# Feed-forward output in three fp16 products, with its low halves made by GpSimd

## Chip, cores and metric

One Trainium2 chip, 8 cores, one launch. Cores 2b and 2b + 1 have image b of four, and each of them one half of the output's 128 channels. The metric is the device time of the slowest core in microseconds (us). Engines: PE is TensorE's matmul part, PEld its weight load, DVE VectorE, ACT ScalarE, POOL GpSimd, SP the engine that issues most DMAs.

## What is computed

Per image (128 channels, 64 x 64 pixels): a 7 x 7 windowed attention of 8 heads, then a token block on 4096 tokens of 128 features, then a long convolution over the tokens by Fourier sums and a mixture of matrices. The change is in the token block, cut to what matters:

```
t  = conv_attention(x) + x                      # tokens x 128
n  = layernorm(t);  a = cumprod(cos(n + theta)) per group of 8
x1 = layernorm(n + a)
q  = cos(phi) * cos(x1[:, :8])                  # 8 features of a token
y  = layernorm(x1 + relu(q @ w1.T + b1) @ w2.T + b2)   # hidden width 2048
t  = t + y
```

All results are float32.

## The kernel before

**Stages.** `prepare` (constants, input statistics, weights) ends in a barrier; `strips` does the attention and the token block for 8 strips of 512 tokens; `spectrum`, `channel_mix` and `inverse` do the convolution. Only the first two are edited.

**The strips.** Every engine has its own hand-written order of work and counts semaphores. Step i runs units u = 0 to 9. The attention of strip i goes through a scores matmul (L520), a masked row minimum on DVE (`dve_max`, L804), exp on ACT (L701), two transposes (L537), each followed by an ACT copy (L709), and the value matmuls (L552). In the same step run the middle of strip i - 1 (norms, cosine: `dve_mid1` to `dve_mid6`, `pool_cos`), the hidden layer of strip i - 2 and the end of strip i - 3 (`dve_fin1` to `dve_fin5`, `pool_choose`). Between unit 9 and the next unit 0 lies the projection (keys, queries, values), which is matmuls without a pause. After step 7 come three drain steps without attention.

**The hidden layer** has 16 tiles f of 128 units, two per unit u = 0 to 7. `pe_hidden` (L591) makes tile f in the one bank psH, `act_relu` (L732) writes it as fp32 to h, and only then may PE write psH again. `pe_output` (L604) multiplies it for the four token groups r by w2T[f] in fp32, which is 8 records of 128 columns; its calls are spread over units 4 to 8, the projection and units 0 to 2 of the next step.

**GpSimd** is strictly in order: the windows of x, three copies that pass the residual tile t0 on (t0m, t0g, t0f, L431), then the cosine of the middle as one run of 11 instructions (`pool_cos`), roots and the choice of channels. DVE takes up the cosine in unit 2 (`dve_mid3`, L843).

**Weights.** `prepare` transposes w2 (16 transposes, 4 ACT copies) and splits w1 in three bf16 parts (DVE), stacks and transposes it (16 matmuls, 4 ACT copies, L252). The first two strips also carry the filter work of `Filters`, slot 10i + u.

Of the kernel before, what the change touches and what calls it, by code (L numbers as in the profile page):

```python
# [19 lines left out]
P = 128  # L20
# [55 lines left out]
def prepare(nc, pers, tok, x, wq, wk, wv, rel_h, rel_w, phi_ffn, theta, w1, b1, w2, b2, g1, be1, g2, be2, sel):  # L76


    with ExitStack() as ctx:
# [24 lines left out]
        w1_in = sb("tw_w1", [P, FT, NQB + 1])  # L104
        b1_in = sb("tw_b1", [FT, P])
        rest = [sb(f"tw_rest{n}", [P, FT, NQB + 1]) for n in range(2)]
        part = [sb(f"tw_part{n}", [P, FT, NQB + 1], BF16) for n in range(3)]
        stack = sb("tw_stack", [P, FT, NST, NQB + 1], BF16)
        w2_in = sb("tw_w2", [P, FT, P])
# [3 lines left out]
        psW = [ctx.enter_context(nc.psum_tensor(f"tw_ps{n}", [P, 4, P], F32)) for n in range(6)]  # L113
# [3 lines left out]
        rows_in, w1_s, w2_s = sem("tw_rows_in"), sem("tw_w1_in"), sem("tw_w2_in")  # L117
# [4 lines left out]
        stacked, turned = sem("tw_stacked"), sem("tw_turned")  # L122
# [4 lines left out]
        def _(sp):  # L127
# [4 lines left out]
            sp.dma_start(w2_in[:], w2.rearrange("e (k f) -> e k f", f=P)).then_inc(w2_s, 16)  # L132
# [3 lines left out]
            for n in range(2):  # L136
                sp.dma_start(pers["half"][:, n:n + 1], sel[EH * n, 0:1].partition_broadcast(P)).then_inc(rows_in, 16)

# [41 lines left out]
        def _(pe):  # L180
# [17 lines left out]
            pe.wait_ge(w1_s, 32)  # L198
            pe.transpose(psW[4][:, 0, 0:FT], b1_in[:], pers["ident"][0:FT, 0:FT]).then_inc(turned, 1)
            pe.wait_ge(w2_s, 16)  # L200
            for k in range(FT):
                mm = pe.transpose(psW[k // 4][:, k % 4, :], w2_in[:, k, :], pers["ident"][:])
            mm.then_inc(turned, 1)
            pe.wait_ge(stacked, 1)
            for k in range(FT):
                if k == 8:
                    pe.wait_ge(by_act, 4)
                mm = pe.matmul(psW[(4 + k // 4) % 6][0:KST, k % 4, :], stack[:, k].rearrange("p n q -> p (n q)"),
                               pers["identb"][:], start=True, stop=True)
                if k % 4 == 3:  # L210
                    mm.then_inc(turned, 1)

        @block.scalar
        def _(act):
# [6 lines left out]
            act.dma_start(b1_in[:], b1.rearrange("(k p) -> k p", p=P)).then_inc(w1_s, 16)  # L221
            act.dma_start(w1_in[:, :, 0:NQB], w1.rearrange("(k p) q -> p k q", p=P)).then_inc(w1_s, 16)
# [24 lines left out]
            act.wait_ge(turned, 2)  # L247
            for n in range(4):
                act.copy(tok["w2T"][:, 4 * n:4 * n + 4, :], psW[n][:]).then_inc(by_act, 1)
            for n in range(4):  # L250
                act.wait_ge(turned, n + 3)
                act.copy(tok["w1s"][:, 512 * n:512 * n + 512].rearrange("p (k f) -> p k f", f=P),  # L252
                         psW[(4 + n) % 6][0:KST, :, :]).then_inc(by_act, 1)
            act.wait_ge(by_act, 10)

        @block.vector
        def _(v):
# [58 lines left out]
            v.wait_ge(w1_s, 32)  # L316
            v.wait_ge(turned, 1)
            ch.link(v.tensor_copy(w1_in[:, :, NQB], psW[4][:, 0, 0:FT]))
            three_parts(v, ch, w1_in[:], [t[:] for t in rest], [t[:] for t in part])
            for n, w in enumerate(W_PARTS):  # L320
                ins = v.tensor_copy(stack[:, :, n, :], part[w][:])
            ins.then_inc(stacked, 1)
# [29 lines left out]
def strips(nc, pers, tok, keep, spectral, yv, x, u_dram, t_dram):  # L352
# [3 lines left out]
    with ExitStack() as ctx:  # L356
# [3 lines left out]
        def sem(name):  # L360
# [18 lines left out]
        t0, t0m, t0g = (sb("st_" + n, [P, NPAIR, P]) for n in ("t0", "t0m", "t0g"))  # L379
        n0, arg, turns, c, x1 = (sb("st_" + n, [P, NPAIR, P]) for n in ("n0", "arg", "turns", "c", "x1"))  # L380

        late = sb("st_late", [P, 5, STOK])
        y, tfin, x1b, t0f = (late[:, n].rearrange("p (r c) -> p r c", r=NPAIR) for n in range(4))
        tt_sb, chosen = late[:, 4], late[:, 3].rearrange("p (r h e) -> p r h e", r=NPAIR, h=2)
# [9 lines left out]
        h = sb("st_h", [P, FT, STOK])  # L394
# [6 lines left out]
        filters = Filters(nc, ctx, keep, h[:].rearrange("p f t -> p (f t)"), late[:].rearrange("p n t -> p (n t)"), (psF, psH))  # L401
# [60 lines left out]
        def pe_project(pe, i, ffn, fin):  # L462
# [29 lines left out]
            for w in range(2 * 2 * NPAIR):  # L492
# [7 lines left out]
                if w % 4 == 3:  # L500
                    mm.then_inc(S["v_ready"], 1)
# [56 lines left out]
        def pe_back(pe, k, att):  # L558
# [7 lines left out]
            for r in range(NPAIR):  # L566
                mm = pe.transpose(psT[0:EH, r * P:(r + 1) * P], chosen[:, r, 0, :], pers["ident"][:])
            mm.then_inc(S["tt_ready"], 1)

        def pe_qt(pe, k, att, i=None):  # L570
# [9 lines left out]
            mm.then_inc(S["qt_ready"], 1)  # L580

        def pe_hidden(pe, k, u, n):

            if n:
                pe.wait_ge(S["relu_even"], 8 * k + u + 1)
            elif u:
# [535 lines left out]
KF = 16  # L1122
# [891 lines left out]
```

## Time and profile before

| | |
|---|---|
| median of 3 runs | 992.21 us (991.55 to 996.34) |
| profiled execution | 995.38 us; span of its slowest core, core 2, 993.7 us; its other cores 982.9 to 991.0 |
| busy of the span | PE 83%, PEld 68%, DVE 64%, ACT 52%, POOL 50% |
| strips with drain | 39.5 to 664.4 us of the span |
| channel mix | 690 to 963.5 us |

How to read it: the rows below come from core 2. In the views by stretch a row is start:end, length, then busy time (x instructions) of PE, PEld, DVE, ACT and POOL, the granted clock of PE (1.00 is 2.4 GHz, 0.50 is 1.2 GHz), the DMA share and GB/s. In timelines a row is start, duration, engine, line, operation, names out<-in, shapes, count, and in brackets the idle time before it and what ended it. A matmul's duration includes its way through the array, so rates are taken from start to start.

### The profile page before, as it was taken

The page shows a single profiled execution, that of the slowest core. Times are in us where ns is not written, and L with a number is a line of the kernel's source. Part 1 is how long each engine was busy: PE and PEld are TensorE (multiplying, and loading weights), DVE is VectorE, ACT ScalarE, POOL GpSimd, SP SyncE. Part 2 cuts the span into 40 slices and gives each one's busy share as a digit, 9 for nine tenths or more (in the row PEclk, how much of TensorE's full clock was granted, in tenths as well). Part 3 has the DMA queues.
Part 4 walks back from the last instruction along what each step waited for, and adds up shares of the span by engine and source line. Part 5 has one row for each costly group of instructions (what it writes and reads, how often), then busy time and mean ns, then how long its engine had stood idle before and what let it go on. Part 6 is the DMA issues. An engine that isn't in the chain of part 4 may idle for free. (4 is left out here: it accounts for less than half of the span.)

```text
span 993.7 us, 25615 instructions; the slowest of 8 cores (982.9 to 993.7 us)
## 1 busy us (share of the span) xinstructions
PE 826.0 (83%) x10080; PEld 672.5 (68%) x10080; DVE 639.5 (64%) x2188; ACT 513.4 (52%) x1205; POOL 501.5 (50%) x631
## 2 busy tenths in 40 slices
PE   0688969999999899998999886907998998989854
PEld 0466746757878577686786654707888888888754
DVE  3447485252466663665645735434999999999982
ACT  2354344365473755637546431204777777777740
POOL 4110152243625537245273363220999999999970
PEclk9775755659999899799997877957999999999996
DMA  6252140000001001010000000016000100000002
GB/s 152 78 144 45 43 60 12 1 2 13 1 2 29 1 3 28 1 28 1 2 18 1 8 11 6 20 31 209 15 12 8 13 7 13 8 11 9 10 10 49
DMA packets 45048, 27.62 MB, mean 28 GB/s; under 512 B 31344, under 2 KB 40704, under 8 KB 44416
## 3 DMA queue, kind: packets, MB, share of 16 engines
q1 hardware_dynamic: 41936, 25.18, 11.2%
q8 instruction: 80, 1.31, 0.5%
q10 hardware_dynamic: 2992, 0.80, 0.5%
q14 instruction: 40, 0.33, 0.1%
HBM read 19.10 MB, written 4.78 MB: 24 GB/s over the span
## 5 line engine op out<-in xcount | busy, mean ns | idle before, releaser
L1814 DVE SCALAR_TENSOR_TENSOR cm_A<-cm_ring,s_V,cm_A 128x256 f32<-128x256 f32 x336 | 160.1, 476 | 0.6
L604 PE MATMUL st_psF<-k_w2T,st_h 128*128 128x128 f32 x1024 | 156.3, 304 | 0.5 <-DVE st_late L879 0.5
L1814 DVE SCALAR_TENSOR_TENSOR cm_B<-cm_ring,s_V,cm_B 128x256 f32<-128x256 f32 x320 | 152.3, 476 | 0.0
L604 PEld LDWEIGHTS st_psF<-k_w2T,st_h 128*128 128x128 f32 x1024 | 136.7, 210 | 20.9 <-issue 19.9
L804 DVE CUSTOM_DVE_ANT_0 st_Sm<-st_psS,k_mask 128x196 f32<-128x196 f32 x256 | 77.0, 356 | 93.1 <-PE st_psS L520 85.2
L709 ACT COPY st_PT<-st_psT 98x512 f32<-98x512 f32 x128 | 74.9, 585 | 111.2 <-PE st_psT L537 111.0
L1870 POOL TENSOR_TENSOR cm_PA<-cm_PA,cm_ZA 128x512 f32<-128x512 f32 x80 | 102.1, 1277 | 52.2 <-ACT cm_ZB L1751 52.2
L537 PE MATMUL st_psT<-k_ident,st_Pr 128*98 128x128 f32 x512 | 100.8, 331 | 18.9 <-ACT st_PT L709 15.4
L1663 PE MATMUL cm_ring<-s_mhl,cm_X1hi 128*128 128x128 f16 (+1 forms) x1152 | 102.6, 218 | 14.7 <-DVE cm_B L1814 13.5
L1663 PE MATMUL cm_ring<-s_mhl,cm_X0hi 128*128 128x128 f16 (+1 forms) x1152 | 102.8, 219 | 12.1 <-DVE cm_B L1814 11.3
L701 ACT ACTIVATE st_Pr<-st_Sm,st_nmax 128x196 f32<-128x196 f32 x256 | 96.3, 449 | 14.1 <-DVE st_nmax L804 14.0
L1870 POOL TENSOR_TENSOR cm_PB<-cm_PB,cm_ZB 128x512 f32<-128x512 f32 x80 | 102.5, 1281 | 0.0
L1663 PEld LDWEIGHTS cm_ring<-s_mhl,cm_X1hi 128*128 128x128 f16 x1152 | 85.9, 98 | 23.4 <-DVE cm_B L1814 22.1
L1751 ACT ACTIVATE cm_ZA<-cm_ring,s_V 128x256 f32<-128x256 f32 x160 | 76.2, 476 | 48.0 <-PE cm_ring L1663 48.0
L537 PEld LDWEIGHTS st_psT<-k_ident,st_Pr 128*98 128x98 f32 x512 | 65.0, 151 | 52.8 <-issue 39.1
L1663 PEld LDWEIGHTS cm_ring<-s_mhl,cm_X0hi 128*128 128x128 f16 x1152 | 87.2, 99 | 19.4 <-DVE cm_B L1814 18.2
L1663 PE MATMUL cm_ring<-s_mhl,cm_X0lo 128*128 128x128 f16 (+1 forms) x576 | 98.3, 219 | 0.0
L1663 PE MATMUL cm_ring<-s_mhl,cm_X1lo 128*128 128x128 f16 (+1 forms) x576 | 97.8, 218 | 0.0
L732 ACT ACTIVATE st_h<-st_psH 128x512 f32<-128x512 f32 x128 | 75.6, 591 | 36.8 <-PE st_psH L591 36.7
L552 PEld LDWEIGHTS st_psO<-st_V,st_PT 98*64 98x64 f32 x2048 | 80.5, 161 | 18.1 <-issue 15.9
L552 PE MATMUL st_psO<-st_V,st_PT 98*64 98x17 f32 x2048 | 86.9, 229 | 0.0
L1751 ACT ACTIVATE cm_ZB<-cm_ring,s_V 128x256 f32<-128x256 f32 x160 | 76.2, 476 | 0.0
(322 smaller groups left out, 1506.1 us busy)
## 6 DMA issues: line engine op xcount, KB each, us to landing
pr_x<-in_x_dram SPq DMA_DIRECT2D x4, 512.0 KB, 10.3
st_strip<-in_x_dram SPq DMA_DIRECT2D x8, 256.0 KB, 3.4
s_f<-table_f SPq DMA_DIRECT2D x1, 2048.0 KB, 9.9
st_h<-in_L_ffn_M_phi_plus_dram SPq DMA_DIRECT2D x16, 128.0 KB, 3.1
st_h<-n_L_ffn_M_phi_minus_dram SPq DMA_DIRECT2D x16, 128.0 KB, 3.3
u_dram<-st_uhl SPq DMA_DIRECT2D x64, 32.0 KB
fw_u<-u_dram SPq DMA_DIRECT2D x8, 256.0 KB, 6.8
s_f2g<-table_f SPq DMA_DIRECT2D x1, 2048.0 KB, 13.9
```

The source lines that it names most:

```text
L537: mm = pe.transpose(psT[0:HALF, (2 * n + hf) * P:(2 * n + hf + 1) * P], Pr[u % 2][:, 2 * part + n, HALF * hf:HALF * hf + HALF], pers["iden ...
L552: mm = pe.matmul(psO[64 * q:64 * q + 64, (HC + 1) * g:(HC + 1) * (g + 1)], PT[s][:, 2 * j + hf, 64 * q:64 * q + 64], V[:, 2 * (2 * r + q) ...
L604: mm = pe.matmul(psF[:, r * P:(r + 1) * P], h[:, f, r * P:(r + 1) * P], tok["w2T"][:, f, :], start=(f == 0 and r == 0), stop=(f == FT - 1) ...
L701: ins = act.activation(Pr[s][:, j, :], Sm[s][:, j, :], ACT.Exp, scale=-1.0, bias=nmax[s][:, j:j + 1])
L709: act.copy(PT[u % 2][:, 4 * part:4 * part + 4, :].rearrange("p w c -> p (w c)"), psT[0:HALF, :])\
L732: act.activation(h[:, 2 * u + n, :], psH[:], ACT.Relu).then_inc(S[("relu_even", "relu_odd")[n]], 1)
L804: ins = v.tensor_tensor_reduce(Sm[s][:, j, :], psS[j][:, 0:KEYS], pers["mask"][:], -1.0, 3.0e38, ALU.add, ALU.min, nmax[s][:, j:j + 1])
L1663: mm = pe.matmul(out[:, 2 * q + v, 0:EH * n], X[blk % 2][hx][:, q ^ r, v].rearrange("d j b -> d (j b)"), mhl[:, hm, r, k:k + n, :].rearran ...
L1751: ins = act.activation(t[:, i, :].rearrange("p (s e) -> p s e", s=4), term(ring[g % NRING][:], i), ACT.Copy, scale=V[:, v, r, blk, k + i:k ...
L1814: v.scalar_tensor_tensor(out=sums(s), in0=term(z, i), scalar=value, in1=so_far, op0=ALU.mult, op1=ALU.add).then_inc(d_summed, 1)
L1870: pool.tensor_tensor(s[:], s[:], z[:], ALU.add).then_inc(p_summed, 1)
```

## The change

- h becomes fp16 in two halves. ACT reads psH twice: once to write the high half, once to write the fp32 tile into one of three buffers that lie where the filters' phi was; `pool_low` subtracts one from the other and writes the low half. The second ACT pass is the one that frees psH, and `act_relu` of tile f waits until the low half of tile f - 3 is done.
- w2T becomes two fp16 halves, scaled; `pe_output` makes three products (high x high, high x low, low x high) per r, so 12 matmuls of 128 columns; `dve_fin1` scales the sum back.
- GpSimd's cosine is cut in three parts with low halves between; the four t0 tiles are used in turn, so the three copies go.
- `dve_mid3` and `dve_mid4` move from unit 2 to unit 3, `dve_mid4c` from 3 to 4.
- The work on w1 and w2 leaves `prepare` and runs in step 0: a chain on DVE ahead of the first `dve_max`, w2's transposes ahead of those of x, w1's in units 1 to 4, and w2's split on DVE in unit 4.
- The drain steps use the four psS banks for hidden tiles, and GpSimd's drain is one list.

```diff
         def act_relu(act, k, u, n, drain=False):
             act.wait_ge(S["h_ready"], FT * k + 2 * u + n + 1)
-            wait(act, "ffn_done", FT * (k - 1) + 2 * u + n + 1)
+            f = 2 * u + n
+            wait(act, "h_lo", FT * k + f + 1 - NFULL)
...
-            act.activation(h[:, 2 * u + n, :], psH[:], ACT.Relu).then_inc(S[("relu_even", "relu_odd")[n]], 1)
+            full, bank = h_full[(FT * k + f) % NFULL], psS[f % 4] if drain else psH
+            wait(act, "ffn_done", FT * (k - 1) + f + 1)
+            act.activation(h[:, 0, f, :], bank[:], ACT.Relu).then_inc(S["h_hi"], 1)
+            act.activation(full, bank[:], ACT.Relu).then_inc(S[("relu_even", "relu_odd")[n]], 1)
...
-            pe.wait_ge(S[("relu_even", "relu_odd")[f % 2]], 8 * k + f // 2 + 1)
+            pe.wait_ge(S["h_lo"], FT * k + f + 1)
             for r in range(NPAIR):
-                mm = pe.matmul(psF[:, r * P:(r + 1) * P], h[:, f, r * P:(r + 1) * P], tok["w2T"][:, f, :],
-                               start=(f == 0 and r == 0), stop=(f == FT - 1), skip_group_check=True)
+                for m, (hh, hw) in enumerate(((0, 0), (0, 1), (1, 0))):
+                    mm = pe.matmul(psF[:, r * P:(r + 1) * P], h[:, hh, f, r * P:(r + 1) * P], tok["w2T"][:, hw, f, :],
...
+        def pool_low(pool, k, f):
+            pool.wait_ge(S["h_hi"], FT * k + f + 1)
+            pool.wait_ge(S[("relu_even", "relu_odd")[f % 2]], 8 * k + f // 2 + 1)
+            pool.tensor_tensor(h[:, 1, f, :], h_full[(FT * k + f) % NFULL], h[:, 0, f, :], ALU.subtract).then_inc(S["h_lo"], 1)
...
+        LOW_AT = [[f for f in (2 * u - 1, 2 * u) if 0 <= f < FT] for u in range(10)]
+        def pool_step(pool, roots, i, mid=True, ffn=True, fin=True, more=True):
+            pool_windows(pool, i)
+            if mid:
+                pool_mid_root(pool, roots, i - 1, 0)
+            for u in range(10):
+                if mid and u == 0:
+                    pool_cos_a(pool, roots, arg[:], turns[:], c[:], 2 * i - 1)
+                if mid and u == 1:
+                    pool_cos_b(pool, roots, turns[:], c[:])
+                if mid and u == 2:
+                    pool_cos_c(pool, roots, turns[:], c[:])
+                if ffn:
+                    for f in LOW_AT[u]:
+                        pool_low(pool, i - 2, f)
+                if mid and u == 3:
+                    pool_mid_root(pool, roots, i - 1, 1)
+                if mid and u == 5:
+                    pool_phase_cos(pool, roots, i - 1)
+                if fin and u == 5:
+                    pool_fin_root(pool, roots, i - 3, 0)
+                if fin and u == 8:
+                    pool_fin_root(pool, roots, i - 3, 1)
+            if fin:
+                pool_choose(pool, i - 3)
...
+        def pool_drain(pool, roots):
+            a, b, c_ = NSTRIP - 3, NSTRIP - 2, NSTRIP - 1
+            pool_mid_root(pool, roots, c_, 0)
+            pool_cos_a(pool, roots, arg[:], turns[:], c[:], 2 * c_ + 1)
+            pool_lows(pool, b, range(0, 2))
+            pool_cos_b(pool, roots, turns[:], c[:])
+            pool_lows(pool, b, range(2, 5))
+            pool_cos_c(pool, roots, turns[:], c[:])
+            pool_lows(pool, b, range(5, 11))
+            pool_mid_root(pool, roots, c_, 1)
+            pool_lows(pool, b, range(11, 14))
+            pool_phase_cos(pool, roots, c_)
...
+        if u == 4:
+            v.wait_ge(S["mx_spread"], 1)
...
+            v.tensor_scalar(self.tok["w2T"][:, 0], self.w2h, mx[:, 2:3], None, ALU.mult).then_inc(S["split"], 1)
+            v.wait_ge(S["split"], 1)
+            v.scalar_tensor_tensor(out=self.tok["w2T"][:, 1], in0=self.w2h, scalar=mx[:, 2:3], in1=self.tok["w2T"][:, 0],
```

## Rows read from the trace of the kernel before

**Rows 1.** The page's busy tenths and granted clock in 40 slices.

```profile
PE   0688969999999899998999886907998998989854
...
PEclk9775755659999899799997877957999999999996
```

**Rows 2.** Busy time by stretch; columns as told in the section on the profile.

```profile
56.90:104.00 47.10, 39.20 (x517) 27.97 (x518) 31.95 (x150) 22.60 (x54) 3.01 (x9) 0.53 0.30 65
...
387.10:452.40 65.30, 61.78 (x700) 47.74 (x702) 37.22 (x164) 35.77 (x78) 29.88 (x45) 0.92 0.05 12
452.40:514.70 62.30, 59.06 (x701) 45.88 (x703) 37.19 (x164) 35.82 (x78) 29.86 (x45) 0.97 0.04 8
...
563.90:605.30 41.40, 27.68 (x128) 20.08 (x128) 20.18 (x69) 10.61 (x18) 21.84 (x30) 0.72 0.05 10
605.30:645.40 40.10, 37.52 (x243) 30.66 (x244) 19.43 (x62) 10.61 (x18) 10.63 (x14) 0.87 0.07 16
```

**Rows 3.** One unit of a steady step (u = 6), timeline of PE and ACT.

```profile
352.50 0.59 PE L520 MATMUL st_psS<-st_K,st_Q 32*64 32x196 f32 x16
...
353.70 0.59 ACT L709 COPY st_PT<-st_psT 98x512 f32<-98x512 f32 x1 [1.10 <-PE st_psT L537]
353.91 1.16 PE L604 MATMUL st_psF<-k_w2T,st_h 128*128 128x128 f32 x8
354.18 0.60 ACT L732 ACTIVATE st_h<-st_psH 128x512 f32<-128x512 f32 x1
354.91 0.60 PE L537 MATMUL st_psT<-k_ident,st_Pr 128*98 128x128 f32 x4
...
357.43 0.58 ACT L732 ACTIVATE st_h<-st_psH 128x512 f32<-128x512 f32 x1
357.91 0.59 PE L520 MATMUL st_psS<-st_K,st_Q 32*64 32x196 f32 x16
```

**Rows 4.** fp16 matmuls of 128 columns in the channel mix, PE timeline.

```profile
762.11 0.28 PE L1663 MATMUL cm_ring<-s_mhl,cm_X0hi 128*128 128x128 f16 x2
...
762.28 0.28 PE L1663 MATMUL cm_ring<-s_mhl,cm_X0hi 128*128 128x128 f16 x2
```

**Rows 5.** Groups of instructions by line: count, busy, mean ns, idle before.

```profile
L604 PE MATMUL st_psF<-k_w2T,st_h 128*128 128x128 f32 x1024 | 156.3, 304 | 0.5 <-DVE st_late L879 0.5
...
L1870 POOL TENSOR_TENSOR cm_PB<-cm_PB,cm_ZB 128x512 f32<-128x512 f32 x80 | 102.5, 1281 | 0.0
...
L431 POOL TENSOR_TENSOR st_t0m<-st_t,st_one 128x512 f32<-128x512 f32 x8 | 8.5, 1063 | 91.8 <-DVE st_t L820 91.5
```

**Rows 6.** The cosine on POOL in a steady step: first, last of 11; then the root.

```profile
320.66 1.04 POOL L1017 TENSOR_TENSOR st_turns<-st_arg 128x512 f32<-128x512 f32 x1 [4.33 <-DVE st_arg L789]
...
333.79 0.62 POOL L1024 TENSOR_SCALAR st_c<-st_c 128x512 f32<-128x512 f32 x1
...
339.16 1.04 POOL L1012 TENSOR_TENSOR st_vm<-st_vm,st_power 128x4 f32<-128x4 f32 x1
```

**Rows 7.** End of prepare and first row minimum, timeline.

```profile
33.54 0.26 DVE L315 TENSOR_SCALAR k_mask<-pr_wtmp 128x196 f32<-128x196 f32 x1
...
37.03 2.03 ACT L252 CAST k_w1s<-tw_ps 54x512 bf16<-54x512 f32 x4 [5.56 <-PE tw_ps L208]
...
39.50 1.28 ACT L1100 ACT_TABLE_LOAD   x1 [0.45 <-PEq L79]
...
57.71 0.36 DVE L804 CUSTOM_DVE_ANT_0 st_Sm<-st_psS,k_mask 128x196 f32<-128x196 f32 x1 [17.68 <-PE st_psS L520]
```

**Rows 8.** Step 1, units 3 and 4, timeline.

```profile
134.68 0.96 PE L520 MATMUL st_psS<-st_K,st_Q 32*64 32x196 f32 x16
...
136.80 2.15 DVE L843 TENSOR_TENSOR st_c<-st_c 128x64 f32<-128x64 f32 x7 [3.31 <-POOL st_c L1024]
...
142.59 2.55 DVE L1426 TENSOR_REDUCE fi_mx<-st_h 128x1 f32<-128x2304 f32 x1
...
146.32 0.96 PE L520 MATMUL st_psS<-st_K,st_Q 32*64 32x196 f32 x16 [0.75 <-DVE st_nmax L804]
```

More of the change, by code:

```diff
@@ L103, in prepare @@
         ph = sb("pr_ph", [P, 3, NQB])
[L104 to L109, printed above, removed]
         th = sb("tw_th", [P, NQB])
@@ L245, in _ @@
             ins.then_inc(by_act, 1)
[L247 to L254, printed above, removed]
+            act.wait_ge(by_act, 2)
         @block.vector
@@ L580, in pe_qt, with pe_hidden @@
             mm.then_inc(S["qt_ready"], 1)
-        def pe_hidden(pe, k, u, n):
+        def pe_hidden(pe, k, u, n, drain=False):
+            if drain:
+                f = 2 * u + n
+                pe.wait_ge(S["qt_copied"], k + 1)
+                if k == NSTRIP - 2 and f < 4:
+                    pe.wait_ge(S["scores_read"], 16 * NSTRIP)
+                else:
+                    at = 8 * k * 2 + f - 4
+                    pe.wait_ge(S[("relu_even", "relu_odd")[f % 2]], at // 2 + 1)
+                pe.matmul(psS[f % 4][:], tok["w1s"][:, P * f:P * f + P], tok["qT"][:], start=True, stop=True)\
+                    .then_inc(S["h_ready"], 1)
+                return
             if n:
@@ L643, in pe_step @@
                     filters.pe(pe, 10 * i + u)
+                if i == 0:
+                    weights.pe(pe, u)
             if fin:
@@ L935, in dve_step @@
                     dve_max(v, i, u)
-                if u == 2 and mid:
-                    dve_mid3(v, mch, i - 1)
-                    dve_mid4(v, mch, i - 1)
                 if u == 3:
@@ new lines, in pool_lows @@
+        def pool_lows(pool, k, fs):
+            for f in fs:
+                pool_low(pool, k, f)
+        def pool_drain(pool, roots):
[10 more added lines that the diff above has]
+            pool_phase_cos(pool, roots, c_)
+            pool_lows(pool, b, range(14, FT))
+            pool_fin_root(pool, roots, a, 0)
+            pool_lows(pool, c_, range(0, 4))
+            pool_choose(pool, a)
+            pool_lows(pool, c_, range(4, 6))
+            pool_fin_root(pool, roots, a, 1)
+            pool_lows(pool, c_, range(6, 10))
+            pool_fin_root(pool, roots, b, 0)
+            pool_lows(pool, c_, range(10, 14))
+            pool_choose(pool, b)
+            pool_lows(pool, c_, range(14, FT))
+            pool_fin_root(pool, roots, b, 1)
+            pool_fin_root(pool, roots, c_, 0)
+            pool_choose(pool, c_)
+            pool_fin_root(pool, roots, c_, 1)
@@ L1078, in _ @@
             sp_load(sp, 0)
+            weights.load(sp, w1, b1)
             filters.load(sp, *spectral)
@@ L1118, in _ @@
             pool.wait_ge(S["one"], 1)
-            run(pool, lambda eng, i, **parts: pool_step(eng, roots, i, **parts), lambda eng, i, **parts: pool_step(eng, roots, i, att=False, more=False, **parts))
+            run(pool, lambda eng, i, **parts: pool_step(eng, roots, i, **parts), lambda eng, i, **parts: None)
+            pool_drain(pool, roots)
 KF = 16
```

248 lines of the change are left out of this document (165 added, 83 removed).

## The prediction

> **What bounds the kernel now.** I read the page's slices first: from slice 5 to 22 PE shows 8 or 9 tenths nearly everywhere and its clock is mostly full, with dips [rows 1]. Then the stretches: a steady step takes 62.3 us, PE is busy for 59.06 of it, ACT for 35.82 and POOL for 29.86 [rows 2]. A busy PE counts each matmul's way through the array, so I looked at one unit: 5.41 us from scores to scores, and every PE instruction starts as the one before has streamed out [rows 3]. So units 5 to 8 and the projection are bound by PE. Units 1 to 4 are not: there DVE waits for POOL's cosine (the last of its 11 instructions ends at 334.41, 13.75 us after the first began [rows 6]) and holds up the row minimum. Steps 0 and 1 are latency chains at a low clock (0.53 from 56.9 to 104 [rows 2]). In the first drain step PE is busy for 27.68 of 41.40 us and POOL for 21.84: the chain through the cosine sets its end; in the second PE is busy for 37.52 of 40.10 [rows 2]. Behind the strips nothing changes. The edit must be judged in six places.
>
> **Prices.** *fp32 output tile.* 8 records; the transpose behind it starts 1.00 us after it (353.91 to 354.91 [rows 3]). *Three fp16 products.* In the channel mix three matmuls with a weight load each take 0.17 us (762.11 to 762.28 [rows 4]), 57 ns each, so 12 take 0.68; with the 0.1 us that the fp32 tile has over its own streaming (8 x 107 ns at 2.4 GHz leave 0.14 of 1.00) I take 0.78. A tile saves 0.22 us at full clock, at most 0.32; at 1.2 GHz both double, 0.45. There are 1024 / 8 = 128 tiles [rows 5]: 28 us if PE were the bound everywhere. *Second ACT pass.* Pass after pass on ACT starts 0.48 us later (353.70 to 354.18 [rows 3]): 16 x 0.48 = 7.7 us per step. *Low half on POOL.* The trace has no subtract of an fp16 tile there. Two different inputs cost 1.28 us [rows 5], one input read twice 1.04 [rows 6]; I take 1.28, since two tiles are read, 1.04 as the low end, and 1.6 as the high one (a quarter more, for the mixed types, a guess at what no row shows). 16 tiles: 20.5 us per step. The three copies that go give 3 x 1.06 = 3.2 back [rows 5]. POOL goes from 29.9 to 47 us of some 60: not over the length of the step, but it is in order.
>
> The Trainium skill, "GPSIMD Engine Reference", § 3.1, puts a two-input elementwise operation at about 2.6 cycles per element, an estimate of 1.11 us for 512; the rows show 1.28, and by 1.11 the 32 low halves of the drain would cost 5 us less.
>
> **Prepare and step 0.** The barrier is now at 39.50, 0.45 after ACT's last w1 copy; DVE's last part without the weights ends about 34.3 (mask done at 33.80, two small operations of 0.5 together) [rows 7]. So -4.7 us. The work comes back in step 0. PE gets 16 transposes ahead of the x transposes, in four groups that wait for DVE from the third on: 2.5 us. DVE then reduces 128 x 2048, which by the reduction of 2304 columns in 2.55 us [rows 8] is 2.3 us, ahead of the first row minimum. Before, that began at 57.71 after 17.68 us of idling [rows 7], so the chain on w1 (some 4 us) is hidden there if its two loads are in by 47; they are issued at about 35.5, and my guess is 4 to 8 us for 2048 tiny pieces each. The first minimum then starts at about 56.7: 3.7 of the 4.7 us are given back. In unit 4 DVE gets the split of w2: one pass of 2048 columns at half, one at full cost, 1.2 + 2.3, and four small ones: 4.3 us, of which the exp behind it can absorb 2.5. Four transpose groups and four ACT copies of 0.5 us add about 1 us in a chain of 5.6 us per unit. So +3 (1.5 to 6) there, and -4.7 + 3.7 + 3 = **+2 us** (0 to +6) in all.
>
> **Step 1.** From the scores of unit 3 to those of unit 4 it takes 11.64 us (134.68 to 146.32) where the spacing of the score groups of other units is 5.6 to 6.1. DVE sat 3.31 us for the cosine, then did the middle and the filters' reduction before the next minimum [rows 8]. With `dve_mid3` a unit later the reduction goes first and the minimum of unit 3 in between, and the cosine comes 1.1 us sooner without the copy. This hole closes to about a normal unit: **-5 us** (-3 to -6.5).
>
> **Steps 2 to 7.** The hard part is units 0 to 4, with T the start of the scores of unit 0; the times before are starts in the timeline of step 4 (T = 323.69), those after are this walk with the prices above. POOL does cos_a (4.7 us) before T, then waits for relu of tile 0 (T + 2.1), low 0 (1.3), cos_b (5.9), low 1 and 2 (to T + 11.9), cos_c (3.1), low 3 (T + 16.3), low 4 (T + 17.6). ACT's relu of tile 4 needs low 1 (T + 10.6, before the change at T + 8.5), that of tile 6 needs low 3: T + 16.3 against T + 13.0. Behind the waiting relu on ACT are the second transposes' copy and the exp, and for these wait PE and then DVE. `dve_mid3` starts at T + 15 against T + 10.7, but no minimum is behind it as before, which held exp of unit 3 back to T + 15.7; now it starts at T + 17.9. The middle root comes after low 6, at T + 21.6, and the minimum of unit 5 at T + 25.3: exp of unit 5 starts at T + 27.4 against T + 27.1 in step 4 (and about T + 25.8 in steps without a dip of the clock). So the first half of a step loses 0.3 to 1.6 us. Then PE is the bound: 7 tiles to unit 8 and 5 in the projection, 12 x 0.22 = 2.6 us gained. Is ACT in the way there? Its loop (transpose, copy, exp, relu twice, hidden tile, output tile, transpose) is 0.63 + 0.49 + 1.40 + 1.06 + 0.38 + 0.78 = 4.74 us, PE's unit 5.41 - 0.44 = 4.97: no, by little. And the longer idle in units 2 to 4 can cost clock: the step with a mean clock of 0.92 takes 65.3 us, the one with 0.97 takes 62.3 [rows 2], so 6.5 us more at half clock cost 3.0. I put 0.8 us per step for that. Net -0.9 us per step (-3.5 to +4), for five steps **-4.5**; step 2 has only the eight early tiles but no end of a strip: **-1**.
>
> **Drain.** First drain step: the chain is DVE norms, root, cosine, middle, root, phase cosine. `pool_drain` lays 2 + 3 low halves into the cosine (6.4 us), 6 ahead of the middle root (7.7, of which DVE's 4.3 us cover part: 3.4), 3 ahead of the phase cosine (3.9 against 3.1 of DVE: 0.8); without the copy -1.2. So +9.4 us, and ACT's relus stand meanwhile, because they need the low halves. Second drain step: before, 37.5 of 40.1 us were PE [rows 2]. Now POOL has 18 low halves (23), 4 roots (5.4), 2 choices (3.7): 32 us to the last low half, by my walk along its list it ends at 644.3 on the old scale where the last output tile ended at 645.3. So the second step gives the 9.4 us back: **0** (-8 with low halves at 1.04, +10 with 1.6).
>
> **Sum.** 2 - 5 - 1 - 4.5 + 0 = -8.5 us. The profiled execution took 995.38 us for a span of 993.7 (1.7 outside it); -8.5 gives 986.9 for that one. It lies 3.2 above the median of three runs, so for the median I say 992.2 - 8.5 = **983.7 us**.
>
> **Rivals.**
> *A, PE-bound throughout.* Low halves at 1.04 and a POOL that keeps up: units 0 to 4 lose nothing, all 16 tiles gain 0.22 to 0.32 us (3.5 to 5 per step), the drain gains 8. 2 - 5 - 3 - 5 x 2.6 - 6 = -25: 967. For it: POOL's sum of 47 us leaves room. Against: it stands in line behind 14 us of cosine just where the relus want it.
> *B, the relus wait for the low halves, and the clock falls (slower).* In units 1 to 4 ACT waits for POOL, PE idles, and its clock stays at 1.2 GHz into the PE-bound part, as from 57 to 104 us [rows 1, 2]. Price: 0.45 us per us at half clock (3.0 / 6.5). It decides once the half-clocked part grows by over 7 us per step; at 12 us more it costs 5.4 and turns the step from -1.7 to +3.7: 6 x 3.7 + 5 in the drain - 3 = +24: 1016. For it: PE's outputs shrink from 2048 to 1536 columns each, and steps without outputs ran at half clock. Against: from unit 5 on PE is as dense as before.
> *C, low halves of 1.6 us.* POOL has 52 us, its waits come to 9: the step is bound by POOL at 62 to 63, the drain +10: 2 - 5 + 3 + 10 = +10: 1002.
> *D, no gain on PE.* If three fp16 products take as long as the fp32 tile, the 12 x 0.22 per step go: -8.5 + 5 x 2.6 = +4.5: 997. The dense rows at 57 ns speak against it, though they share weight loads' timing with nothing else.
>
> The Trainium skill, "TensorE: Matmul & The Clock Gate", § Back-to-back issue gap, gives some 81 ns for a stream of load and matmul of 128 columns; 12 of these would be an estimate of 0.97 us, which is rival D. The row of the channel mix shows 57 ns with a load each.
>
> **How the numbers follow.** Chances: forecast 0.45, A 0.14, B 0.17, C 0.12, D 0.06, the rest 0.06 for a wait I have not seen (slower). A measurement here tells about 0.5%, so faster means below 987.2 and slower above 997.2. The forecast's own spread (974 to 992) puts 0.36 below and 0.09 between; A is faster; D and a third of C are no change; B, two thirds of C and the rest are slower. Together faster 0.50, same 0.19, slower 0.31. The range reaches from A's 966 over C to 1010, which leaves out the dearer half of B.
>
> **What would show it.** The fp16 group at about 0.75 us per tile, start to start; 128 low halves on POOL near 1.28; the barrier near 34.8; the 11.64 us hole gone; unit spacing of 5.0 in units 5 to 7; ACT's relus of tiles 4 to 6 waiting for POOL in units 2 and 3; the first drain step 9 us longer and the second shorter. The forecast is wrong if low halves cost other than 1.2 to 1.4, if the mean clock of the steady steps falls below 0.9, or if step 0 gives back more than prepare saves by over 6 us.

## The result, and the profile after

The changed kernel takes 1063.2 us (median of 4 runs, 1060.1 to 1067.1) against 991.9 us of the kernel before beside it: a ratio of 1.071, 95% interval 1.066 to 1.076. It is **71 us slower**, where 8.5 us less was forecast and 1010 us was the upper end. Any kernel here has some executions in which the cores of one die run a few per cent slower; the ratios below leave these out. The profiled execution took 1067.07 us for a span of 1065.3 us, 71.6 us over the span before.

The page's slices of the changed kernel, the lines that answer to [rows 1]:

```profile
PE   1678889889899899898898994590899999898864
...
PEclk9965856667869668678678555575788899999996
```

PE is about as busy as before, but its granted clock stands mostly at 5 to 8 tenths through the strips. Busy time by stretch of the changed kernel, core 2 (stretch, length, busy time of PE, PEld, DVE, ACT, POOL, granted clock, DMA share, GB/s), the lines that answer to [rows 2]: units 0 to 7 of step 0, steps 4 and 5, the two drain steps.

```profile
54.60:101.00 46.40, 37.77 (x498) 26.86 (x498) 35.17 (x153) 23.38 (x54) 3.17 (x9) 0.54 0.34 72
342.10:419.80 77.70, 70.43 (x760) 51.99 (x761) 43.14 (x164) 43.62 (x94) 45.17 (x57) 0.73 0.04 10
419.80:493.50 73.70, 68.87 (x760) 51.13 (x760) 43.38 (x164) 43.65 (x94) 45.24 (x57) 0.73 0.05 11
630.00:682.20 52.20, 24.73 (x176) 16.04 (x174) 27.30 (x65) 18.37 (x34) 36.65 (x42) 0.56 0.04 8
682.20:719.70 37.50, 34.30 (x350) 26.49 (x351) 23.13 (x54) 18.41 (x34) 27.03 (x28) 0.69 0.05 12
```

Step 4 took 63.4 us before and takes 77.7 us, step 5 took 65.3 and takes 73.7. PE's busy time in a step rose by 7 to 10 us though its work shrank, and its clock fell from 0.95 and 0.92 to 0.73. DVE's busy time rose from 37.2 to 43.1 us although it got no new work in a step. Placed by score groups and output tiles of core 2 ("the last unit" of a step is from here on the start of its last scores, those of unit 7), the 71.6 us lie so: up to the start of step 2 -1.8 (199.1 before, 197.3 after), from there to the last unit of step 7 +62.9 (352.8, 415.7), from that unit to the last output tile +13.2 (93.2, 106.4), behind it -2.7.

One caution on core 2: from 390 us on, its clock between the dips to 0.50 is 0.81 and not 1.00 (last section). Cores 6 and 7 show no 0.81. Core 7 still has a span of 1057.3 us at a mean clock of 0.79, and needs 408.4 us from step 2 to the last unit, so this level is not what makes the kernel slow; at most some 8 us of the profiled execution can be its doing.

Groups of instructions by line of the changed kernel (out, in, shapes, count, busy us, mean ns, idle before and who ended it), beside [rows 5]:

```profile
L1016 POOL TENSOR_TENSOR st_h<-fi_phis,st_h 128x512 f16<-128x512 f32 x128 | 148.3, 1178 | 74.3 <-ACT fi_phis L731 73.5
...
L597 PE MATMUL st_psF<-k_w2T,st_h 128*128 128x128 f16 x1536 | 141.7, 264 | 2.5 <-DVE st_late L880 2.5
...
L730 ACT ACTIVATE st_h<-st_psH 128x512 f16<-128x512 f32 x96 | 56.7, 590 | 12.8 <-PE st_psH L583 10.5 <-POOL st_h L1016 1.9
...
L781 DVE TENSOR_SCALAR st_late<-st_late,st_mvf,st_vf 128x128 f32<-128x128 f32 x64 | 37.5, 645 | 19.8 <-POOL st_vf L1022 19.8
L781 DVE TENSOR_SCALAR st_early<-st_early,st_mvm,st_vm 128x128 f32<-128x128 f32 x32 | 27.0, 903 | 2.5 <-POOL st_vm L1022 1.7
...
L771 DVE BATCH_NORM_STATS2 st_stf<-st_late 128x6 f32<-128x128 f32 x64 | 13.9, 279 | 0.3
```

A low half takes 1.18 us. In the steps the relus hardly wait for them (1.9 us in all). But DVE's norm scales went up, while the statistics of the same norms stay at 279 ns. Their groups in the kernel before:

```profile
L780 DVE TENSOR_SCALAR st_late<-st_late,st_mvf,st_vf 128x128 f32<-128x128 f32 x64 | 25.2, 455 | 10.8 <-POOL st_vf L1012 10.8
...
L780 DVE TENSOR_SCALAR st_n<-st_arg,st_mvm,st_vm 128x128 f32<-128x128 f32 x32 | 8.9, 343 | 1.7 <-POOL st_vm L1012 1.5
```

So 343 ns became 903 and 455 became 645. To see why, DVE and POOL in unit 5 of step 4 of the changed kernel, timeline:

```profile
369.56 3.38 POOL L1016 TENSOR_TENSOR st_h<-fi_phis,st_h 128x512 f16<-128x512 f32 x3
369.74 3.54 DVE L781 TENSOR_SCALAR st_early<-st_early,st_mvm,st_vm 128x128 f32<-128x128 f32 x4
...
373.18 1.15 POOL L1016 TENSOR_TENSOR st_h<-fi_phis,st_h 128x512 f16<-128x512 f32 x1 [0.23 <-ACT fi_phis L731]
373.32 1.56 DVE L858 TENSOR_TENSOR st_early<-st_early,k_g 128x512 f32<-128x512 f32 x1
...
376.62 0.36 DVE L805 CUSTOM_DVE_ANT_0 st_Sm<-st_psS,k_mask 128x196 f32<-128x196 f32 x1
```

Four norm scales take as long as the three low halves beside them, and the multiplication by g1 runs until 0.55 us past the next one. The next row minimum starts 6.9 us after the first norm scale. Row minima, whose scores come from PSUM, are 0.36 us as before.

### The profile page after: what moved, and what is told of

Read it like the earlier page. It is cut to its first block and busy times, and to the rows that moved or that the text cites. A ratio compares the mean times of both kernels' runs of the same rounds, so it can differ in the third digit from the quotient of the medians.

```text
span 1065.3 us, 27037 instructions; the slowest of 8 cores (1044.7 to 1065.3 us)
## 1 busy us (share of the span) xinstructions
PE 877.6 (82%) x10594; PEld 702.5 (66%) x10594; DVE 699.1 (66%) x2205; ACT 574.7 (54%) x1329; POOL 622.7 (58%) x735
## 5 line engine op out<-in xcount | busy, mean ns | idle before, releaser
L1016 POOL TENSOR_TENSOR st_h<-fi_phis,st_h 128x512 f16<-128x512 f32 x128 | 148.3, 1178 | 74.3 <-ACT fi_phis L731 73.5
L597 PE MATMUL st_psF<-k_w2T,st_h 128*128 128x128 f16 x1536 | 141.7, 264 | 2.5 <-DVE st_late L880 2.5
L597 PEld LDWEIGHTS st_psF<-k_w2T,st_h 128*128 128x128 f16 x1536 | 122.7, 122 | 30.5 <-issue 21.4
L518 PE MATMUL st_psT<-k_ident,st_Pr 128*98 128x128 f32 x512 | 117.7, 373 | 19.2 <-ACT st_PT L704 16.9
L1839 PE MATMUL cm_ring<-s_mhl,cm_X0hi 128*128 128x128 f16 (+1 forms) x1152 | 108.0, 226 | 7.7 <-DVE cm_B L1990 7.2
L518 PEld LDWEIGHTS st_psT<-k_ident,st_Pr 128*98 128x98 f32 x512 | 73.6, 171 | 56.8 <-issue 36.0
L533 PEld LDWEIGHTS st_psO<-st_V,st_PT 98*64 98x64 f32 x2048 | 93.9, 184 | 20.7 <-issue 19.8
L1839 PE MATMUL cm_ring<-s_mhl,cm_X0lo 128*128 128x128 f16 (+1 forms) x576 | 104.1, 226 | 0.0
L1839 PE MATMUL cm_ring<-s_mhl,cm_X1lo 128*128 128x128 f16 (+1 forms) x576 | 103.0, 224 | 0.0
L533 PE MATMUL st_psO<-st_V,st_PT 98*64 98x17 f32 x2048 | 100.4, 244 | 0.0
## 6 DMA issues: line engine op xcount, KB each, us to landing
s_f2g<-table_f SPq DMA_DIRECT2D x1, 2048.0 KB, 13.2
```

The costliest lines, as they stand in the source:

```text
L518: mm = pe.transpose(psT[0:HALF, (2 * n + hf) * P:(2 * n + hf + 1) * P], Pr[u % 2][:, 2 * part + n, HALF * hf:HALF * hf + HALF], pers["iden ...
L533: mm = pe.matmul(psO[64 * q:64 * q + 64, (HC + 1) * g:(HC + 1) * (g + 1)], PT[s][:, 2 * j + hf, 64 * q:64 * q + 64], V[:, 2 * (2 * r + q) ...
L597: mm = pe.matmul(psF[:, r * P:(r + 1) * P], h[:, hh, f, r * P:(r + 1) * P], tok["w2T"][:, hw, f, :], start=(f == 0 and r == 0 and m == 0), ...
L1016: pool.tensor_tensor(h[:, 1, f, :], h_full[(FT * k + f) % NFULL], h[:, 0, f, :], ALU.subtract).then_inc(S["h_lo"], 1)
L1839: mm = pe.matmul(out[:, 2 * q + v, 0:EH * n], X[blk % 2][hx][:, q ^ r, v].rearrange("d j b -> d (j b)"), mhl[:, hm, r, k:k + n, :].rearran ...
```

## Experiments

Ratios are to the kernel before on the same chip, with 95% intervals; 0.01 is 9.9 us. Unless a diff says otherwise the base is the changed kernel.

**1. The moved parts alone.** One relu pass into fp32, one fp32 product, w2 scaled into one fp32 tile:

```diff
-            for m, (hh, hw) in enumerate(((0, 0), (0, 1), (1, 0))):
-                mm = pe.matmul(psF[...], h[:, hh, f, ...], tok["w2T"][:, hw, f, :], ...)
+            mm = pe.matmul(psF[...], h32[:, f, ...], w32[:, f, :], ...)
-            act.activation(h[:, 0, f, :], bank[:], ACT.Relu).then_inc(S["h_hi"], 1)
-            act.activation(full, bank[:], ACT.Relu)...
+            act.activation(h32[:, f, :], bank[:], ACT.Relu)...
-                        pool_low(pool, i - 2, f)
```

> The changed kernel with the feed-forward output as one fp32 product again, one relu pass of ScalarE and no low halves; the weights in the first strip, the four t0 tiles, the later cosine series and the drain's other banks stay. It computes the reference. Two theories of the 71 us: the fp16 products lower TensorE's clock by themselves (P), or the second relu pass and the low halves lengthen the units and the clock follows (H). Both expect the time of the kernel before or a little less, 984 to 993 us, clock 0.86 to 0.90 on all cores. Third theory, the moved parts cost (M: later cosine series, drain banks): over 1010 us.

Measured: 1.0034 (1.0015 to 1.0054). The moved parts together cost 3 us; theory M falls.

**2. Helpers kept, fp32 product.** As 1, but with the second pass, and

```diff
-            pool.tensor_tensor(h[:, 1, f, :], h_full[...], h[:, 0, f, :], ALU.subtract)...
+            pool.tensor_tensor(h_full[...], h_full[...], h32[:, f, :], ALU.subtract)...
```

> The changed kernel with both relu passes and a subtraction of 512 columns on GpSimd for every tile, with all their waits, but the output as one fp32 product (it waits for GpSimd's subtraction as the fp16 products do; the subtraction's result is not used). It computes the reference. P (the fp16 products lower the clock by themselves) expects it near the kernel before: 990 to 1005 us, clock 0.85 or more. H (the helpers lengthen the units, the clock follows) expects little change from the changed kernel: over 1045 us, clock 0.80 or less. In between, 1005 to 1045 us, the two share it.

Measured: 1.068 (1.064 to 1.072), clock 0.84 to 0.86. The whole loss is there without one fp16 product. Beside full helpers the fp16 products are worth next to nothing (1.068 against 1.071).

**3. Low half of 4 columns.**

```diff
-            pool.tensor_tensor(h[:, 1, f, :], h_full[...], h[:, 0, f, :], ALU.subtract)
+            pool.tensor_tensor(h[:, 1, f, 0:4], h_full[...][:, 0:4], h[:, 0, f, 0:4], ALU.subtract)
-                for m, (hh, hw) in enumerate(((0, 0), (0, 1), (1, 0))):
+                for m, (hh, hw) in enumerate(((0, 0), (0, 1), (0, 0))):
```

> The changed kernel with GpSimd's low half cut to 4 of 512 columns and the third product taking the high half again; waits, both relu passes and 12 fp16 matmuls of 128 columns for a tile stay. It leaves out the low half of the hidden layer. If GpSimd's 1.18 us per tile, or its slowing of VectorE beside it, is what lengthens the units: under 1015 us and VectorE's first-norm scale back from 0.90 to 0.35 us. P expects over 1045 us, clock still under 0.80. The second relu pass as the cause expects 1045 us or more as well, with the norm scale back at 0.35 us.

Measured: 1.0057 (1.0043 to 1.0071). Groups of this kernel, core 2:

```profile
L781 DVE TENSOR_SCALAR st_late<-st_late,st_mvf,st_vf 128x128 f32<-128x128 f32 x64 | 21.6, 398 | 14.8 <-POOL st_vf L1022 14.8
...
L781 DVE TENSOR_SCALAR st_early<-st_early,st_mvm,st_vm 128x128 f32<-128x128 f32 x32 | 8.9, 343 | 2.5 <-POOL st_vm L1022 1.7
```

The same place in its step 4, timeline:

```profile
350.99 0.35 POOL L1016 TENSOR_TENSOR st_h<-fi_phis,st_h 128x4 f16<-128x4 f32 x2
351.17 1.11 DVE L781 TENSOR_SCALAR st_early<-st_early,st_mvm,st_vm 128x128 f32<-128x128 f32 x4
352.32 0.69 DVE L858 TENSOR_TENSOR st_early<-st_early,k_g 128x512 f32<-128x512 f32 x1
...
354.76 0.36 DVE L805 CUSTOM_DVE_ANT_0 st_Sm<-st_psS,k_mask 128x196 f32<-128x196 f32 x1
```

The low halves are worth 65 us. The row minimum now comes 3.6 us behind the first norm scale, not 6.9.

**4. A fourth product.**

```diff
-                for m, (hh, hw) in enumerate(((0, 0), (0, 1), (1, 0))):
+                for m, (hh, hw) in enumerate(((0, 0), (0, 1), (1, 0), (1, 1))):
```

> The changed kernel with a fourth fp16 product (low half by low half): 16 matmuls of 128 columns for a tile in place of 12, nothing else. It computes the reference. H expects it slower: 4 x 0.06 us x 128 tiles is 29 us at the full clock and up to 55 us at the lower one, so 1085 to 1115 us. P, if it is the lighter load of TensorE that lowers the clock, expects a higher clock (over 0.80) and 1045 us or less.

Measured: 1.060 (1.055 to 1.065), clock 0.84 to 0.86 in place of 0.74 to 0.82. Neither expectation holds: with a third more work on the tile the kernel is 1% faster and the clock higher, but P's 1045 us is not reached. Part of the difference in clock is the level of 0.81, which this run's profile shows on no core. On cores 6 and 7, which do not show it in the changed kernel either, the mean clock still goes from 0.82 and 0.79 to 0.86 and 0.85, and the span from 1044.7 and 1057.3 to 1039.8 and 1044.4 us. So the lighter tile seems to cost clock, about as much as it saves; it is not the 71 us.

**5. No wait for the low half.** From 2:

```diff
-            pe.wait_ge(S["h_lo"], FT * k + f + 1)
+            pe.wait_ge(S[("relu_even", "relu_odd")[f % 2]], 8 * k + f // 2 + 1)
```

> The fp32 products with both relu passes and GpSimd's subtractions (1062 us), but an output tile waits for its relu alone, not for the subtraction. It computes the reference. Theory W: output tiles that wait for low halves hold TensorE, so the time falls to near the kernel without low halves, 1000 to 1015 us. Theory L: VectorE's instructions are blocked while GpSimd's subtraction runs (norm scale 0.90 to 1.07 us in place of 0.34), VectorE is late with the row minima, TensorE gets holes and its clock falls: the time stays over 1050 us and the norm scale over 0.9 us.

Measured: 1.065 (1.060 to 1.070). W falls: PE's output tiles do not need the low half in time. ScalarE's relu of a tile still waits in this run for the low half three tiles back; in the steps of the changed kernel that wait is the 1.9 us above. What is left for the steps is that the low half harms by running.

**6. Half a low half.** As 3, with 256 columns:

> The changed kernel with a low half of 256 of the 512 columns, the third product taking the high half again; it leaves out the low half of the hidden layer. With 4 columns the time was 1000 us, with 512 it is 1063. L: the price follows the time that GpSimd's subtractions take (0.6 us each in place of 1.18), 1020 to 1040 us, norm scale between 0.34 and 0.90 us. W: only what outlasts the slack of several units counts, so under 1008 us.

Measured: 1.015 (1.010 to 1.021), 1010 us, below what L expected and just above W's 1008. The norm scale is at 485 ns (norm one) and 508, the subtraction at 699. The first 256 columns cost 10 us, the second 256 more than 50: the cost is not in proportion. My reading, which no run here isolates: late minima cost little until they let the clock fall.

**7. Next to no helpers.** As 3, and the second relu pass cut too:

```diff
-            act.activation(full, bank[:], ACT.Relu)
+            act.activation(full[:, 0:4], bank[:, 0:4], ACT.Relu)
```

> The changed kernel with low half and second relu pass cut to 4 columns each, the third product taking the high half again: the three fp16 products with next to no helpers; it leaves out the low half. It prices the second pass against the kernel with 4-column low halves (1000 us), and the fp16 products against the one with fp32 products and one pass (996.5 us). If the second pass costs 0.5 to 1 us in each early unit: 985 to 993 us. If the lighter fp16 tile brings nothing, or lowers the clock: 995 to 1000 us. If it brings 0.22 us for 12 tiles in every step as forecast: 975 to 985 us.

Measured: 0.972 (0.968 to 0.977), 967.4 us. Three fp16 products in place of one fp32 gain 31 us against 1 (1.0034 - 0.9721), more than I expected; the second pass costs 33 us (1.0057 - 0.9721). By stretch, step 4 up to its last unit in 3 and then in 7:

```profile
326.93:365.61 38.68, 31.84 (x431) 21.41 (x431) 20.49 (x104) 30.12 (x68) 16.07 (x35) 0.82 0.01 2
```

```profile
319.05:352.97 33.92, 29.05 (x431) 19.53 (x431) 20.52 (x104) 24.69 (x68) 16.93 (x35) 0.90 0.01 2
```

The changed kernel takes 44.34 us for this stretch at a clock of 0.69. The second pass is paid twice. It delays the first four units of the step by 2.0 us at full clock in both kernels. Then the last two units before the last scores take 8.56 and 6.31 us at clocks of 0.50 and 0.72 in 3, and 7.34 and 4.79 us at 0.60 and 1.00 in 7.

**8. Norm scale in another form.**

```diff
-                                        ALU.subtract, ALU.mult))
+                                        ALU.subtract, ALU.mult, accum_out=norm_sum[:, r:r + 1]))
```

> The changed kernel, with every norm scale of VectorE also writing its sum over the row (one more read of an accumulator each, 0.08 us); nothing else. The norm scale is the instruction that GpSimd's low halves lengthen most (0.34 to 0.90 us). L as a matter of the port form (the Trainium skill, SBUF: State Buffer, on the shared port pair, holds that a tensor_scalar which also writes its accumulator does not use the pair): the norm scale returns to 0.35 us plus the read, VectorE gains up to 24 us of busy time in the strips, and the time falls to 1035 to 1055 us. If VectorE is slowed in another way, or its lateness does not set the time: norm scale still near 0.9 us, or the time within 1% of 1063 us.

Measured: 1.043 (1.041 to 1.046), 27 us under the changed kernel. In this form the instruction writes other values than the norm's, so only its time counts. Groups of this kernel:

```profile
L782 DVE TENSOR_SCALAR_CACHE_REDUCE st_late<-st_late,st_mvf,st_vf 128x128 f32<-128x128 f32 x64 | 22.1, 401 | 19.2 <-POOL st_vf L1023 19.2
...
L782 DVE TENSOR_SCALAR_CACHE_REDUCE st_early<-st_early,st_mvm,st_vm 128x128 f32<-128x128 f32 x32 | 11.1, 403 | 2.6 <-POOL st_vm L1023 2.6
```

Both are at 0.40 us with the low halves running beside them as before; the multiplication by g1, a form with two SBUF inputs, still takes 1.15 us against 0.69 in 3. So the blocking belongs to the form of DVE's instruction, not to DVE as a whole. The Trainium skill, "SBUF — State Buffer", § Who interferes with whom, says this as a rule: GpSimd works through VectorE's second port pair; a VectorE instruction uses that pair when it has two SBUF inputs, or one in a two-port mode (a tensor_scalar may enter it, but not the form that writes its accumulator); whichever engine starts first has the pair for its whole instruction, and the other waits. The rows here agree, with the norm scales at 401 and 403 ns in this form, statistics at 279 ns and row minima at 356. How much of the other 38 us that the low halves cost is blocking of the two-input forms, and how much the waiting of other work for GpSimd, no run here separates.

**9. Low half by VectorE.** In the steps only; the last two strips' stay on GpSimd:

```diff
                 if att and u < 8:
                     dve_max(v, i, u)
+                if ffn and k_low(i):
+                    for f in [f for f in (2 * u - 2, 2 * u - 1) if 0 <= f < FT]:
+                        dve_low(v, i - 2, f)
```

> The changed kernel with the low halves of the six strips inside the steady steps taken by VectorE, behind each unit's row minima (0.8 to 0.9 us each, some 13 us per step), those of the last two strips still by GpSimd. It computes the reference. L: nothing blocks VectorE, its busy time per step goes from some 38 to 51 of 65 us: 1005 to 1035 us, norm scale back at 0.34 us. If VectorE's own 13 us per step weigh as much as the blocking: 1040 to 1070 us.

Measured: 1.035 (1.030 to 1.040). They take 741 ns each. From the start of step 2 to the last unit core 2 needs 374.5 us, as the kernel of 3 does (374.6), though DVE does 11 us more in a step (48.5 against 37.3 us in step 4). What is left lies behind the last unit: 103.0 us to the last output tile against 79.6 in 3.

**10. Low half straight from the bank.** As 9, without a second pass:

```diff
+            v.scalar_tensor_tensor(out=h[:, 1, f, :], in0=psH[:], scalar=0.0, in1=h[:, 0, f, :],
+                                   op0=ALU.max, op1=ALU.subtract).then_inc(S["h_lo"], 1)
```

> The changed kernel; in the six strips inside the steady steps ScalarE makes one pass, and VectorE takes the low half straight from the PSUM bank, max(bank, 0) minus the high half, some 0.75 us each; the next hidden tile waits for it. The last two strips stay as they are. It computes the reference. From the kernel without helpers (967 us): VectorE's 12 us per step add what its 13 us added before (29 us), and the bank's wait for VectorE's queue some 0 to 3 us per step: 985 to 1015 us. If the hidden tiles' wait for VectorE in its long units takes more than the second relu pass gave, over 1029 us.

Measured: 1.078 (1.075 to 1.081), slower than the changed kernel. Waits of this kernel (who, for whom, us, times, longest):

```profile
PEld st_psH L581 <- DVE st_h L1027: 74.5, 59, 5.0
DVE st_h L1027 <- ACT st_h L730: 60.1, 52, 3.4
PE st_psH L581 <- DVE st_h L1027: 57.2, 52, 4.6
```

There is one bank for hidden tiles, and its release now stands in DVE's queue.

**11. The series back in the third unit.** `dve_mid3` and `dve_mid4` in unit 2, `dve_mid4c` in unit 3, as in the kernel before. On 1 (`fp32_series_early`), on the changed kernel (`series_early`) and on 7 (`one_pass_early`):

> The fp32 kernel with the weights in the first strip, four t0 tiles and the drain's banks (996.5 us), with the cosine series and its statistics back in the third unit of a step, as in the kernel before. It computes the reference. If the later series is what lengthened its steady steps (64.9 us against 63.1 us in the mean): 984 to 990 us, under the kernel before. If not: 993 to 998 us.

Measured: **0.984** (0.981 to 0.987), 977 us: the fastest complete kernel here, 16 us under the kernel before. By stretch, step 4 up to its last unit:

```profile
327.98:358.69 30.71, 28.87 (x399) 20.47 (x399) 20.53 (x104) 24.09 (x55) 12.23 (x21) 1.00 0.01 2
```

The clock is whole, and DVE waits for POOL's cosine 4.7 us in all, where it waited 24.5 us in the kernel before. The later series cost 19 us (1.0034 - 0.984).

> The changed kernel with the cosine series and its statistics back in the third unit of a step. It computes the reference. If the later place costs what it costs the fp32 kernel (17.7 us): 1040 to 1050 us. If GpSimd's cosine, now behind low halves in its queue, comes late for the third unit, so that the later place was a remedy: 1060 to 1075 us.

Measured: 1.047 (1.043 to 1.050), 24 us under the changed kernel. Yet the remedy theory sees something: here DVE meets low halves with all seven products of the series (two SBUF inputs each). Timeline, DVE and POOL:

```profile
492.23 5.61 DVE L844 TENSOR_TENSOR st_early<-st_early 128x64 f32<-128x64 f32 x7 [6.19 <-POOL st_early L1043]
```

```profile
492.16 4.62 POOL L1017 TENSOR_TENSOR st_h<-fi_phis,st_h 128x512 f16<-128x512 f32 x4
```

Seven products that took 2.14 us beside no low half take 5.61 beside four.

> The fp16 products with low half and second relu pass cut to 4 columns (967 us), with the series in the third unit again; it leaves out the low half. If both gains add (29 us for the lighter products, 17.7 us for the series): 947 to 953 us. If they are the same gain, time in which TensorE's clock is whole, taken twice: 960 to 968 us.

Measured: 0.987 (0.985 to 0.990), 981.4 us: slower than with the late series (967.4), against both expectations. GpSimd's 4-column subtractions wait for relus ahead of its cosine, and DVE waits 27.1 us for the cosine where the fp32 kernel waits 4.7. The fp16 products gain nothing there (0.987 against the 0.984 of the fp32 kernel). Whether they would without that queue was not tried alone.

**12. The complete fp16 kernel at its cheapest.** Kernel 9 with the early series (`low_by_dve_early`), then also with the last two strips' low halves on DVE, 4 to 10 of them ahead of `dve_fin1`, the rest between the parts of the drain (`all_low_by_dve`):

> The fp16 kernel whose low halves VectorE takes in the steady steps (1029 us), with the series in the third unit again. It computes the reference. If the series' place is worth the same here: 1010 to 1015 us, above the kernel before. To beat the kernel before it would have to gain 35 us.

Measured: 1.015 (1.013 to 1.018), 1008 us: a gain of 19 us like that of the fp32 kernel, and still above the kernel before.

> The fp16 kernel with the series in the third unit, VectorE taking all low halves: in the steps behind the row minima, in the drain beside GpSimd's cosine and roots. It computes the reference. The kernel with the last two strips' low halves on GpSimd takes 1009 us, and its part behind the last unit 103.5 us against 79.6 us without low halves. If that is GpSimd's line: 985 to 995 us, that part 80 to 90 us. If VectorE's chain through the norms is as much in the way: 1000 to 1010 us.

Measured: 0.995 (0.992 to 0.998); from the last unit to the last output tile 88.1 us in place of 103.5. Of the 23.9 us that this part had over the kernel without low halves, 15.4 went with GpSimd's low halves; whether by its shorter line or by an unblocked DVE, this run does not tell. This kernel computes what the change wanted in the time of the kernel before or a little less, 76 us under the changed one; but the fp32 kernel of 11 beats it by 1%.

## Why the prediction was wrong

**The sum by the runs.** Moved parts +3 us (1), three fp16 products -31 (7), second relu pass +33 (3 against 7), low halves +65 (3). These are the stages of one way from the kernel before to the changed one, so they add up to the 71 us by themselves, and the shares hold in this order alone: with both helpers in place the fp16 products gain nothing over one fp32 product (1.071 against 1.068). All four were priced in my working; two were priced as nearly free. Of the low halves' cost core 2 has 41 us between the start of step 2 and the last unit (415.7 against 374.6 in 3) and 27 us behind it; core 7, which has no clock of 0.81, has 34 us in the steps (408.4 against 374.6).

**The step that failed: "Steps 2 to 7", -4.5 and -1, measured +62.9 us.** My walk through units 0 to 4 asked only who waits for a low half, and let the relus of tiles 4 and 6 start 2 and 3 us later for it; in all the steps together the relus wait 1.9 us. It kept every DVE duration from the trace of before, though I put 20.5 us per step of a two-input SBUF instruction beside it. In step 4 DVE's busy time grew by 5.9 us: 4.0 in the norm scales, 0.9 in the multiplication by g1 (0.69 to 1.56 us), 0.8 in the addition at the end of a strip (0.69 to 1.53 us). Norm scales and multiplication stand ahead of the row minimum, and behind that stand exp, transposes and PE. I had no rival for this; it should have been the slower one. Rival B named the clock but, for the steps, a wrong cause.

**The second failure: the second relu pass.** I let 0.48 us per tile be absorbed on ACT, since its loop of 4.74 us stayed under PE's 4.97. But a hidden tile's bank is held through both passes: the changed kernel's PE waits 22.9 us in all for it in front of hidden tiles (11.1 for the single relu before). With it the first four spacings of a step are 2.41, 3.92, 5.70 and 4.64 us at full clock (3), without it 2.07, 3.42, 5.29 and 3.86 (7): 2.0 us per step. By the last unit of step 4 it is 4.8 us (38.68 against 33.92), at a clock of 0.82 in place of 0.90, and over the kernel 33 us.

**The clock.** I named a mean clock under 0.9 as what would show the forecast wrong; it was 0.73. I put 0.8 us per step for it. My price of 0.45 us per us at half clock came from steps that differ by one dip; here the last unit before the last scores of step 4 takes 8.57 us at a mean clock of 0.60, where the same unit takes 4.99 us at 1.00 in step 3 of kernel 3. That lighter tiles lower the clock is suggested by 4, on the two cores where the levels are the same.

**The fp16 tile.** Forecast 0.78 us, measured 0.68. PE of the changed kernel at full clock, timeline:

```profile
351.54 0.84 PE L597 MATMUL st_psF<-k_w2T,st_h 128*128 128x128 f16 x12
352.22 1.00 PE L518 MATMUL st_psT<-k_ident,st_Pr 128*98 128x128 f32 x4
```

So a tile gains 0.32 us, rival A's end, and D falls. The kernel with next to no helpers takes A's 967 us (967.4), but A had 16 us of gain in steps 2 to 7 and 6 in the drain, where core 2 of that kernel gains 11 (341.7 against 352.8 us) and 13 behind the last unit: that the two times meet is in part luck. Rival C's 1.6 us for a low half was wrong too: 1.18, under my 1.28 and nearer to the 1.11 us that I had worked out from the Trainium skill, "GPSIMD Engine Reference", § 3.1. Low halves as cheap as that did most of the harm.

**Drain.** Forecast 0 from +9.4 and -9.4. The first drain step went from 41.4 to 52.2 us (+10.8), the second from 40.1 to 37.5 (-2.6): it did not give back what I said. Another 5 us lie between the last unit and the first drain step. The first step's number is near the forecast, but half of it by luck. Timeline of the changed kernel, POOL, DVE and ACT:

```profile
643.36 2.26 POOL L1016 TENSOR_TENSOR st_h<-fi_phis,st_h 128x512 f16<-128x512 f32 x2
...
657.87 6.91 POOL L1016 TENSOR_TENSOR st_h<-fi_phis,st_h 128x512 f16<-128x512 f32 x6
```

```profile
658.00 7.21 DVE L844 TENSOR_TENSOR st_early<-st_early 128x64 f32<-128x64 f32 x7 [7.95 <-POOL st_early L1042]
```

```profile
644.59 0.60 ACT L730 ACTIVATE st_h<-st_psS 128x512 f16<-128x512 f32 x1 [7.95 <-issue]
```

The five low halves inside the cosine lengthen it from 13.8 to 19.3 us (6.4 us more was forecast). The six ahead of the middle root do not hold it up as a line, for GpSimd is through them 2.7 us before it can start; but the seven products of the series beside them take 7.21 us in place of 2.15. The relus do wait here, as forecast: four of them stand still for 21.0 us together, the first until the first of the two low halves at 643.36 is done. Without low halves the part behind the last unit is 27 us shorter.

**What held.** Up to step 2 -3 was forecast and -1.8 measured. Timeline of the changed kernel (end of prepare, then step 1, scores of units 3 and 4), for [rows 7] and [rows 8]:

```profile
35.02 1.28 ACT L1164 ACT_TABLE_LOAD   x1 [12.48 <-PEq L84]
...
137.67 0.96 PE L501 MATMUL st_psS<-st_K,st_Q 32*64 32x196 f32 x16 [0.52 <-DVE st_nmax L805]
...
143.55 0.96 PE L501 MATMUL st_psS<-st_K,st_Q 32*64 32x196 f32 x16
```

The barrier came at 35.0 (forecast 34.8), the hole of 11.64 us became 5.88. But what closed it there, the later series, costs 19 us in the steady steps of the fp32 kernel (11): the part I counted as a gain was a larger loss outside step 1.

## What to carry to other kernels

Before giving an idle GpSimd work on SBUF, list what VectorE runs beside it: here instructions with two SBUF inputs and plain tensor_scalars stretched to GpSimd's duration (3.54 us beside 3.38, 5.61 beside 4.62). If they stand ahead of what TensorE waits for, price them first. VectorE itself took the same work without a measurable cost in the steps (374.5 against 374.6 us). A helper that lengthens latency-bound units can pay again in TensorE's clock. And do the parts of a change one at a time: here the bundle hid a version 1.6% faster than the kernel before.

## What was not expected of the hardware

In the changed kernel's profile core 2 shows a third level of granted clock, 0.81, beside 0.50 and 1.00: in the strips from 390 us on and in the channel mix with PE busy throughout, and 1.00 a little later. Core 3 does the same, cores 0, 1, 4 and 5 show it from the end of the drain or the mix on, cores 6 and 7 not at all. By stretch, core 2:

```profile
800.00:850.00 50.00, 49.98 (x695) 48.78 (x693) 49.89 (x128) 38.77 (x94) 46.62 (x47) 0.81 0.07 10
900.00:950.00 50.00, 45.00 (x704) 41.97 (x702) 49.83 (x128) 36.54 (x93) 46.98 (x48) 1.00 0.07 10
```

DVE is busy for 49.9 of 50 us in both stretches and sets the mix, which so loses little; the projection behind the last unit of step 4, at a mean of 0.78, takes 33.4 us, against 27.9 at 1.00 in 3. What brings it is open. And with a fourth product on top of three the kernel was 1% faster at a higher clock: here more useful work on TensorE cost nothing.
